# Reordering the work of four engines ahead of a dequantized MLP

**Trace summary.** One profiled execution on the slowest core, in us unless ns is written; L12 is line 12 of the kernel. 1 busy time (PEld: TensorE's weight loads), 2 busy tenths in 40 slices (PEclk: granted clock), 3 DMA queues, 4 the chain that ended last, 5 costly groups with the idle time before them and its releaser, 6 DMA issues.

```text
span 248.6 us, 4232 instructions; the slowest of 8 cores (247.5 to 248.6 us)
## 1 busy us (share of the span) xinstructions
PE 236.4 (95%) x1501; PEld 209.9 (84%) x1501; DVE 168.9 (68%) x414; ACT 121.9 (49%) x229; POOL 99.9 (40%) x147
## 2 busy tenths in 40 slices
PE   8699989999999999999999999999999889999993
PEld 6589978888888888888888888889888747999992
DVE  3597877998989873417784343338984786657955
ACT  2783655566565532423532335454343754558423
POOL 2766688778877920003290000900310232710003
PEclk9999999999999999999999999999999999999998
DMA  6962103242321007000000049920000000000002
GB/s 139 224 198 68 41 27 99 92 129 78 109 86 48 0 0 211 2 0 0 3 0 0 3 134 204 126 12 1 0 3 0 0 0 5 0 3 0 0 3 84
DMA packets 11093, 13.25 MB, mean 53 GB/s; under 512 B 3360, under 2 KB 9792, under 8 KB 10944
## 3 DMA queue, kind: packets, MB, share of 16 engines
q1 hardware_dynamic: 11072, 12.98, 21.7%
HBM read 12.45 MB, written 0.52 MB: 52 GB/s over the span
## 4 chain that ended last, share of the span: by engine, by line
PE 79%; DVE 10%; ACT 4%; issue 2%; POOL 2%; DMA 2%; DVEq 0%; POOLq 0%
PE ps L440 25%; PE ps L442 24%; PE ps L441 24%; DMA x<-x_in 2%; PE ps L456 1%; DVE code L1206 1%; PE ps L659 1%; DVE spare L1274 1%; ACT qT L920 1%; PE ps L705 1%; ACT xh L877 1%; DVE field L1210 1%; DVE code L1217 1%; DVE xl L1162 1%; POOL grstd L1750 1%
## 5 line engine op out<-in xcount | busy, mean ns | idle before, releaser
L440 PE MATMUL ps<-xl,wfh 128*128 128x512 f32 (+1 forms) x136 | 52.8, 388 | 1.0 <-DVE xl L1162 0.9
L442 PE MATMUL ps<-xh,wfl 128*128 128x512 f32 (+1 forms) x136 | 51.8, 381 | 0.0
L441 PE MATMUL ps<-xh,wfh 128*128 128x512 f32 (+1 forms) x136 | 51.6, 379 | 0.0
L982 ACT ACTIVATE hh<-ps 128x512 fp32r<-128x512 f32 x32 | 19.2, 599 | 42.4 <-DVE ps L1352 42.4
L442 PE MATMUL ps<-wfh,hl 128*128 128x256 f32 x128 | 36.2, 283 | 0.0
L440 PE MATMUL ps<-wfl,hh 128*128 128x256 f32 x128 | 36.1, 282 | 0.0
L441 PE MATMUL ps<-wfh,hh 128*128 128x256 f32 x128 | 36.1, 282 | 0.0
L1352 DVE TENSOR_TENSOR ps<-hid,ps 128x512 f32<-128x512 f32 x32 | 22.0, 687 | 20.7 <-PE ps L442 12.3
L1715 POOL TENSOR_TENSOR weight<-code,sc 128x384 f32<-128x384 fp8e4 x32 | 31.1, 992 | 3.1 <-DVE code L1217 3.1
L1356 DVE TENSOR_TENSOR hl<-ps,hh 128x512 fp32r<-128x512 f32 x32 | 22.0, 689 | 14.5 <-ACT hh L982 14.5
L440 PEld LDWEIGHTS ps<-xl,wfh 128*128 128x128 f32 x136 | 25.7, 189 | 5.7 <-DVE xl L1162 1.3
(11 more groups left out here) (259 smaller groups left out, 564.6 us busy)
## 6 DMA issues: line engine op xcount, KB each, us to landing
pk<-packed SPq DMA_DIRECT2D x16, 192.0 KB, 2.5
sc<-scales SPq DMA_DIRECT2D x16, 192.0 KB
w1raw<-w SPq DMA_DIRECT2D x1, 1408.0 KB, 8.7
x<-x_in SPq DMA_DIRECT2D x4, 256.0 KB, 4.4
wcraw<-wl SPq DMA_DIRECT2D x1, 1024.0 KB, 6.4
waraw<-wqkv SPq DMA_DIRECT2D x3, 256.0 KB, 5.2
w2raw<-w SPq DMA_DIRECT2D x4, 128.0 KB, 8.1
out<-x SPq DMA_DIRECT2D x4, 128.0 KB, 1.8
```

The source lines that it names most:

```text
L440: pe.matmul(dst, ah, bl, start=start and k == 0, stop=False, skip_group_check=not group_check)
L441: pe.matmul(dst, ah, bh, start=False, stop=False, skip_group_check=not group_check)
L442: last = pe.matmul(dst, al, bh, start=False, stop=stop and k == n - 1, skip_group_check=not group_check)
L982: act.activation(hh[n % SLOTS][:], ps[:, par * 2 + 1, :], ACT.Copy).then_inc(S["hid_hi"], 1)
```

**Starting point.**

| | before |
|---|---|
| measured, median of 3 | 250.66 us (249.94 to 250.69) |
| profiled execution, its span on the slowest core (core 4) | 248.6 us |
| spans of the eight cores | 247.5 to 248.6 us |
| TensorE busy (PE) | 236.4 us, 95% |
| VectorE busy (DVE) | 168.9 us, 68% |
| ScalarE busy (ACT) | 121.9 us, 49% |
| GpSimd busy (POOL) | 99.9 us, 40% |

**Reference program.**

```python
x = x + layernorm(attn0(layernorm(x)))      # 4 x 1024 tokens, 256 wide
x = x + layernorm(mlp(layernorm(x)))        # 2048 hidden units, 4-bit weights with scales
x = x + layernorm(attn1(layernorm(x)))      # 16 heads
x = x + layernorm(moe(layernorm(x)))        # 8 experts, top 2

def attn0(x, W, b):
    q, k, v = split(x @ W + b, 3)
    qn, kn = q / norm(q, axis=1), k / norm(k, axis=1)     # norms over the tokens
    return qn * sum(kn * v, axis=1, keepdims=True)
```

**Patch.** VectorE, not GpSimd, makes the low half of the first piece's tokens, between the statistics of the third and the fourth piece. The norm of the fourth piece, on VectorE, no longer waits for the third on ScalarE, and counts on a semaphore of its own, `last_xn`. ScalarE takes the fourth piece's high half and the weights' high halves ahead of other copies. VectorE decodes the codes of step 0 after the product matrix's low half, and not before it. On TensorE the third query turn stands before the second half of the first MLP products. In the MLP loop, VectorE spreads the codes of step 5 behind the hidden low half of block 1.

```diff
         def norms_to(F):
+            return 1 if F == 0 else F
 # TensorE
             front(FB + 1)
             mlp_pre(1, first, False, ((1, ""),))
+            attention_turn(2)
             pe.wait_ge(S["f_lo"], FB + 2)
             mlp_pre(0, rest)
             mlp_pre(1, rest)
-            attention_turn(2)
             attention_turn(3)
 # ScalarE
             def tokens_hi(p):
-                act.wait_ge(S["f_xn"], p + 1)
+                if p < 3:
+                    act.wait_ge(S["f_xn"], p + 1)
+                else:
+                    act.wait_ge(S["last_xn"], 1)
...
-            weights_turned(K, 1)
             tokens_hi(3)
-            front(0)
             act.wait_ge(S["wk_raw"], 16)
             act.activation(wah[:, K], waraw[:, K], ACT.Copy).then_inc(S["wa_hi"], 1)
-            pack(0)
-            weights_turned(Q, 2)
+            weights_turned(K, 1)
             act.wait_ge(S["wq_raw"], 16)
             act.activation(wah[:, Q], waraw[:, Q], ACT.Copy).then_inc(S["wa_hi"], 1)
+            front(0)
+            pack(0)
...
             weights_turned(V, 3)
+            weights_turned(Q, 2)
             pack(1)
 # VectorE
             def last_piece_norm():
                 dve.wait_ge(S["f_rstd"], 4)
-                dve.wait_ge(S["f_xn"], 3)
...
-                last.then_inc(S["f_xn"], 1)
+                last.then_inc(S["last_xn"], 1)
...
-            for p in range(2 * NG):
+            for p in range(3):
                 piece_stats(p)
-            dve.wait_ge(S["a_lo"], 1)
+            tokens_lo(0)
+            piece_stats(3)
             tokens_lo(1)
             last_piece_norm()
             tokens_lo(2)
             tokens_lo(3)
             front_lo(0)
-            codes(0)
             gram_lo(0)
             gram_lo(1)
+            dve.wait_ge(S["b_made"], 5)
             dve.wait_ge(S["gram"], 2)
             dve.tensor_tensor(colkv[:, 0, :], ps[:, 3, GA:GA + KC], bq[:, 2:4], ALU.mult).then_inc(S["col_step"], 1)
-            dve.wait_ge(S["b_made"], 5)
             dve.wait_ge(S["col_step"], 1)
             dve.tensor_tensor(colkv[:, 1, :], colkv[:, 0, :], bcross[:], ALU.add).then_inc(S["col_step"], 1)
-            dve.wait_ge(S["wt_made"], 3)
+            codes(0)
+            dve.wait_ge(S["wt_made"], 2)
...
+            dve.wait_ge(S["wt_made"], 3)
             dve.wait_ge(S["rows"], KC + 1)
 # VectorE, the MLP loop
-                if 1 <= n and n + AHEAD < FC:
+                if 2 <= n and n + AHEAD < FC:
                     codes_spread(n + AHEAD)
...
-                if n == 0:
-                    codes_spread(AHEAD)
+                if n < 2:
+                    codes_spread(n + AHEAD)
 # GpSimd
             piece_rstd(0)
             piece_rstd(1)
-            pool.wait_ge(S["a_hi"], 1)
-            pool.tensor_tensor(xg[:, 0:PT, 1, 0:D], normed(0), xg[:, 0:PT, 0, 0:D].bitcast(F32), ALU.subtract) \
-                .then_inc(S["a_lo"], 1)
             piece_rstd(2)
             piece_rstd(3)
```

More of the change, by code:

```diff
@@ L304, in halves_bank, with norms_to @@
             return ((T1, 3), (0, 1), (3, O1))[F - 1][part]
+        def norms_to(F):
+            return 1 if F == 0 else F
         def update_piece(U):
@@ L310, in build_program @@
                  "idle_ready half_ready wa_hi wa_lo edge_ready "
-                 "eps_ready f_stats f_mv f_rstd f_xn f_turned f_hi f_lo "
+                 "eps_ready f_stats f_mv f_rstd f_xn last_xn f_turned f_hi f_lo "
                  "u_turned u_stats u_mv u_rstd u_shift u_off u_added g_stats g_mv g_rstd g_added g_shift g_off h_stats h_mv h_rstd h_xn h_turned h_hi h_lo x_shifted end_stats end_mv end_rstd end_mean end_centred end_added "
@@ L460, in front @@
             def front(F):
-                pe.wait_ge(S["f_xn"], F + 1)
+                pe.wait_ge(S["f_xn"], norms_to(F))
                 turn_piece(T0 + F % 2, xn[:, F % 2]).then_inc(S["f_turned"], 1)
@@ L1140, in front_aggregate @@
                 if F >= 2:
-                    dve.wait_ge(S["f_xn"], F - 1)
+                    dve.wait_ge(S["f_xn"], norms_to(F - 2))
                 else:
@@ L1515, in _ @@
             dve.wait_ge(S["f_mv"], FD)
-            dve.wait_ge(S["f_xn"], FD)
+            dve.wait_ge(S["f_xn"], norms_to(FD - 1))
             dve.wait_ge(S["f_turned"], FD)
@@ L1662, in front @@
                 if F >= 2:
-                    pool.wait_ge(S["f_xn"], F - 1)
+                    pool.wait_ge(S["f_xn"], norms_to(F - 2))
                 pool.tensor_tensor(frstd[:, s], fmv[:, s, :, 1], neghalf[:, 0:PT], ALU.pow).then_inc(S["f_rstd"], 1)
@@ L1789, in _ @@
             update_rstd(UA + 1)
-            pool.wait_ge(S["f_xn"], FB + 1)
+            pool.wait_ge(S["f_xn"], norms_to(FB))
             pool.wait_ge(S["dq_hi"], 2)
@@ L1797, in _ @@
             update_shift(UA + 1)
-            pool.wait_ge(S["f_xn"], FB + 2)
+            pool.wait_ge(S["f_xn"], norms_to(FB + 1))
             pool.wait_ge(S["dq_first"], 1)
@@ L1859, in _ @@
             pool.wait_ge(S["u_added"], UC)
-            pool.wait_ge(S["f_xn"], FD)
+            pool.wait_ge(S["f_xn"], norms_to(FD - 1))
             for pair in range(2):
```

**Predicted.** TensorE, busy for 95% of the span, was taken to bound the kernel, after a serial chain ahead of the MLP. Savings of 0.9 + 0.55 (1.45) and 0.1, 1.55 us, gave 249.1 us, 8 times in 10 between 248.2 and 250.2.

**Outcome.** The kernel needs nearly the same time, 0.46% less.

The changed kernel takes 249.23 us (median of 22 executions) where the kernel before took 250.57 us beside it. The ratio is 0.9954, with a 95% interval of 0.9938 to 0.9971: 1.15 us faster (0.73 to 1.55), as 250.57 times one minus the ratio. Executions in which a die ran at a lower clock are left out of the ratio.

A forecast was written before the change was run, and what follows sets the result against it.

The forecast's parts named there:

- The earlier matrix: Ahead of the MLP: with the halving on VectorE, third and fourth pieces and the product matrix come about 0.9 us sooner.
- 0.55 us from the low half before the decoding: Before the row products: VectorE takes the low half 0.7 us sooner, 0.55 counted because the values' matrix-vector product holds TensorE.
- The decoding ends about when the first rows are ready: Before the dot products: decoding without GpSimd beside it takes some 0.9 us, ending about when first rows are ready.
- Some 0.3 us sooner in the loop: MLP loop: step 5's decoding behind the hidden low half brings that forward some 0.3 us; 0.1 counted.
- Nothing from the moved query turn: Before the MLP: the turn fills TensorE's 0.70 us wait, but TensorE then waits for the first hidden low half; nothing gained.

**Why the prediction was nearly right in its sum, and where its steps were not.**

The forecast was 249.1 us, by 1.55 us saved: 0.9 from an earlier product matrix, 0.55 from taking the matrix's low half before the decoding, 0.1 in the MLP loop, nothing from the moved query turn and nothing lost at the dot products. Measured were 249.23 us, and a ratio of 0.9954 (0.9938 to 0.9971), 1.15 us. On a core whose tokens came early, 1.3 us was saved from the first statistics to the end. The total came near in part by luck: a loss that the forecast put at nothing, and gains that it had too small, made up for each other in part.

The main cause: the row products of the first attention (the tokens' product matrix times the weights) start sooner, 12.38 us after the core's first statistics instead of 13.82. Of these 1.44 us TensorE gives 0.41 back at the dot products, wins 0.3 in the MLP's first round, and keeps 1.3 to the end. The later decoding is the part that the measured gain cannot do without: with the decoding of step 0 alone put back, the ratio to the kernel before is 1.0009 (0.9975 to 1.0043). Only part of that loss is the wait itself: where the clock held and the tokens were early, the row products came at 13.32 us and about half the gain stayed; in four of the eight executions that count the slowest core's mean clock was only 0.983 to 0.992. And the later decoding alone, in the kernel before, gives 0.9996 (0.9973 to 1.0020). By the traces, the parts of the lead on such a core, counted in this order, are: the decoding 0.69 us (13.84 to 13.15), the norm of the fourth piece and ScalarE's order about 0.15 (13.15 to 13.00; which of the two was not tried apart), VectorE's halving 0.63 (13.00 to 12.37). The order of counting matters: taken away from the whole change, the decoding costs 0.95 us at the row products (12.37 to 13.32).

Point by point:

- "The earlier matrix, 0.9 us, because ScalarE no longer waits 0.88 us for GpSimd's factor." The size was near: the copy of the matrix's sums starts 0.80 us sooner (12.03 to 11.23). The reason failed as the main one. With GpSimd held up by two small operations ahead of that factor, the third piece's norm started at 6.45 us again, as late as before, and the rows only slipped from 12.37 to 12.62. What counts is when the first low products start on TensorE, 5.39 us before and 4.76 with the change; from there to the end of the matrix TensorE takes 6.41 to 6.61 us before and 6.41 to 6.44 with the change, without an idle stretch over 0.1 us on any core.
- "0.55 us from the low half before the decoding." Mis-sized a little: 0.66 us, as the time from the sums' copy to the first row product falls from 1.80 to 1.14 us. The reason held, also that the matrix-vector product of the values would be the next limit: with the change TensorE goes from it to the row products without a gap. That the decoding is slow beside GpSimd had been reckoned with, but not how slow it can be: when both of its short operations meet a subtraction of GpSimd's they take over 1 us each.
- "The decoding ends about when the first rows are ready", so nothing lost at the dots. This step failed: 0.40 us is handed back, from the first row product to the first query turn 6.07 us instead of 5.67. The decoding took the 0.9 us that the forecast gave it (16.67 to 17.56 us on core 7), but the first row product had started at 16.15. The trace puts about 0.25 us on the first dot, which waits for the decoding (1.33 us after the first row product, not 1.08), and the rest on a small sum between the dots that takes 0.40 us instead of 0.16 while GpSimd scales the weights of step 0 from 17.64 to 19.35 us; it ended at 19.38. No run took these two apart.
- "Some 0.3 us sooner in the loop, which VectorE's later work may take back: 0.1." The 0.3 us was right, the deduction was not: the whole 0.31 us stays. The loop's first round takes 4.34 us instead of 4.65; with the codes of step 5 spread at their old place again it takes 4.64 to 4.67 us, and the fourth round starts 0.28 us later. At the new place the field operation takes 0.26 us and not 0.85, and VectorE waits 0.67 us for ScalarE's high half instead.
- "Nothing from the moved query turn." Right by the traces: from the products before the turn to the loop it is as long as before; the wait for the second tokens, 0.70 us, became 0.26 us there and 0.34 us for the first hidden low half. No run put the turn back alone.
- Not seen at all: the halving on VectorE stands behind the statistics of the third piece and so waits for that piece's transfer. Where the piece landed 3.94 us after the first statistics instead of 2.3, the low products started at 5.87 us, later than with GpSimd's halving (5.38 to 5.40 us on all cores). Putting the halving back on GpSimd kept the whole measured gain: 0.9956 (0.9937 to 0.9975). The likely reason, which no run shows by itself, is that the slowest of eight cores sets the time: from the first statistics to the end, the cores take 242.7 to 243.8 us with the change, and 243.3 to 243.4 with the halving put back.

So 0.80 + 0.66 - 0.40 + 0.31 gives 1.37 us on a core with early tokens, where the forecast had 1.55; the loss put at nothing and the gains undersized partly cancel, and late transfers take more on some cores.

One core shows what happens to the decoding beside GpSimd. With the decoding of step 0 put back, on a core where both of its short operations met GpSimd's, they ran from 15.60 to 16.78 and from 16.81 to 18.05 us, and GpSimd's two subtractions from 15.44 to 17.94, 1.25 us each: each of VectorE's operations ended within 0.15 us of the end of one of GpSimd's. The Trainium skill, "SBUF — State Buffer", section "Who interferes with whom", says of the port pair that VectorE's faster modes share with GpSimd: "Whoever issues first gets the shared pair for the whole instruction; the other fully blocks". The trace agrees with that: 1.18 us there, 0.20 us for the same operation with GpSimd idle.

**What to carry to other kernels.**

Ahead of a long stretch that one engine fills, look for every operation of another engine that stands between its last input and its next product, and move what is not needed yet behind the hand-over; then count what it delays at its new place, here 0.40 of 0.69 us. A faster engine for a step is worth nothing if its queue first waits for a transfer: halving the first tokens on VectorE started TensorE's low products 0.6 us sooner, but only on cores where the third piece had already landed. When a run is meant to delay one engine, see in its trace that it didn't delay another as well.

**What was not expected of the hardware.**

With the decoding of step 0 put back ahead of the low half, three of eight cores in the profiled execution lost a further 1.3 to 1.5 us between the row products and the first query turn. On one of them TensorE had been busy for 1.09 and 1.07 us of two stretches of 2 us, with a wait of 1.84 us in between; then its granted clock fell to 0.50, which is 1.2 GHz, for two us, was 0.68 in the next two and 1.00 in the two behind them, TensorE being busy for 2.00, 2.00 and 1.87 us. The other two had waited 1.64 and 1.08 us. Two cores that waited 0.82 and 0.81 us stayed at 1.00; so did one that had waited 1.43 us, but for the weights and earlier, in the middle of the matrix, so the length of one wait does not decide it alone. The Trainium skill, "TensorE: Matmul & The Clock Gate", section "What's actually happening", has it that "the default state is throttled, and activity releases the throttle". The trace agrees so far: the clock fell behind the wait and came back while TensorE was busy. So a wait ahead of a busy stretch can cost more than its own length, and the time of an eight-core program can rise by it when only some of the cores are hit.
